# Order of the last two blocks in the second feed-forward layer: product(9) moved up, down products tile by tile

### What does this kernel compute?

```python
# x [16, 256, 512]; layer 0 (cross attention, MXFP8 feed-forward) and the
# scan-based mixture of layer 1 come first; then:
def _L1_ffn_ref(x, gate_up_packed, gate_up_scales, down_packed, down_scales):
    w_gu = _dequant_fp4(gate_up_packed, gate_up_scales, 128)     # [2*1408, 512]
    w_down = _dequant_fp4(down_packed, down_scales, 128)         # [512, 1408]
    gate_up = jnp.einsum('bsh,oh->bso', x, w_gu)
    gate, up = (gate_up[..., :I], gate_up[..., I:])
    h = jax.nn.silu(gate) * up
    y = jnp.einsum('bsi,hi->bsh', h, w_down)
    rms = jnp.sqrt(jnp.mean(y * y, axis=-1, keepdims=True) + 1e-6)
    return y / rms
x = x + jnp.tanh(g_ffn[1]) * _L1_ffn_ref(_layernorm(x), ...)
```

### What was edited?

Product(9) moves in VectorE's program from behind gate_group(10, 3) to behind up_group(10, 1). ScalarE's h3_high(9) moves ahead of up_part(10, 3) and silu3(10). GpSimd waits for product(9) before fp4_low(10). TensorE takes the down products of blocks 9 and 10 in another order: tiles 0 to 2 of block 9, tiles 0 to 2 of block 10, tile 3 of block 9, tile 3 of block 10.

```diff
@@ VectorE
                 if i < NSTEP:
                     gate_group(i, 1)
                     up_group(i, 1)
+                if i == NSTEP - 1:
+                    product(i - 1)
                 if i < NSTEP:
                     gate_group(i, 2)
                     up_group(i, 2)
                     gate_group(i, 3)
-                if i:
+                if i and i != NSTEP - 1:
                     product(i - 1)
@@ GpSimd
                 if i == NSTEP:
+                    pool.wait_ge(h3_ready, NSTEP - 1)
                     fp4_low(FB - 1)
                 add_parts(i - 1)
@@ ScalarE
+                if i == NSTEP - 1:
+                    h3_high(i - 1)
                 if i < NSTEP:
                     up_part(i, 3)
                     silu3(i)
-                if i:
+                if i and i != NSTEP - 1:
                     h3_high(i - 1)
@@ TensorE
-            def down3(i, half):
+            def down3(i, tiles):
...
-                for t in (range(NT // 2), range(NT // 2, NT))[half]:
+                for t in tiles:
...
-                if half and i < FB - 1:
+                if tiles[-1] == NT - 1 and i < FB - 1:
                     mm.then_inc(down3_done, 1)
...
-            for i in range(NSTEP + 2):
-                if i < NSTEP:
-                    products(i, (0, 1, 2, 3, 4, 5, 6, 7))
+            for i in range(NSTEP):
+                products(i, (0, 1, 2, 3, 4, 5, 6, 7))
                 if i >= 2:
-                    down3(i - 2, 0)
-                    down3(i - 2, 1)
+                    down3(i - 2, range(NT))
+            down3(NSTEP - 2, range(NT - 1))
+            down3(NSTEP - 1, range(NT - 1))
+            down3(NSTEP - 2, range(NT - 1, NT))
+            down3(NSTEP - 1, range(NT - 1, NT))
```

### Where does the old version spend its time?

How to read it: one execution, slowest core, us unless ns; L and a number is a source line. 1 busy time by engine, 2 the same in 40 slices (tenths; PEclk the granted TensorE clock), 3 DMA queues, 4 the chain that set the end, 5 groups by cost and what they waited for, 6 DMA issues and landing times.

```text
span 361.3 us, 4793 instructions; the slowest of 8 cores (358.7 to 361.3 us)
## 1 busy us (share of the span) xinstructions
PE 312.1 (86%) x1389; PEld 236.7 (66%) x1389; DVE 300.2 (83%) x547; ACT 230.2 (64%) x403; POOL 227.1 (63%) x241
## 2 busy tenths in 40 slices
PE   1799889978799999999999999999135999999982
PEld 1678667355577787777778777677113667878762
DVE  2868998888879999999999887947870899999873
ACT  1697868397677766878667767441433476777633
POOL 3677854668669998799888993545862123253443
PEclk9999997899899999999999999999755999999998
DMA  5994111110123434443411000200100012121003
GB/s 154 305 310 135 59 58 58 32 30 29 58 58 92 94 113 87 99 113 110 103 60 29 2 0 6 70 1 3 36 0 0 0 32 44 38 71 38 2 0 116
DMA packets 15186, 23.87 MB, mean 66 GB/s; under 512 B 2101, under 2 KB 5941, under 8 KB 15160
## 3 DMA queue, kind: packets, MB, share of 16 engines
q1 hardware_dynamic: 15160, 23.57, 23.5%
HBM read 22.51 MB, written 1.05 MB: 65 GB/s over the span
## 4 chain that ended last, share of the span: by engine, by line
PE 67%; DVE 13%; ACT 6%; POOL 6%; issue 5%; DMA 2%; SPq 0%; DVEq 0%; POOLq 0%
PE bank L65 41%; PE bank L1522 11%; PE bank L1407 8%; PE bank L1425 3%; DMA w_tiles<-in_w_tiles 2%; POOL rstd L1000 1%; DVE ln_stats L700 1%; DVE bank L599 1%; POOL x_residual L1011 1%; PE bank L1373 1%; POOL w_tiles L964 1%; ACT rounders L1144 1%; PE bank L1365 1%; ACT mx_weights_hi L1159 1%; PE bank L1355 1%
## 5 line engine op out<-in xcount | busy, mean ns | idle before, releaser
L964 POOL TENSOR_TENSOR w_tiles<-w_tiles,rounders 128x512 f32<-128x512 f32 x48 | 55.9, 1164 | 25.1 <-ACT rounders L1144 24.8
L65 PE MATMUL bank<-mx_weights_hi,xT_hi 128*128 128x512 f32 x128 | 54.6, 427 | 0.0
L65 PE MATMUL bank<-mx_weights_lo,xT_hi 128*128 128x512 f32 x128 | 51.0, 399 | 0.0
L65 PE MATMUL bank<-mx_weights_hi,xT_lo 128*128 128x512 f32 x128 | 50.9, 398 | 0.0
L1159 ACT ACTIVATE mx_weights_hi<-bank 128x512 fp32r<-128x512 f32 x48 | 28.6, 596 | 28.4 <-PE bank L1407 28.4
L990 POOL TENSOR_TENSOR up_sums<-up_sums,up_parts 128x512 f32<-128x512 f32 x11 | 14.3, 1301 | 48.7 <-DVE fp_words L674 35.7
L1139 ACT ACTIVATE rounders<-bank 128x512 bf16<-128x512 f32 x68 | 40.3, 593 | 6.9 <-DVE bank L632 6.7
L638 DVE SCALAR_TENSOR_TENSOR w_tiles<-rounders,bank 128x512 f32<-128x512 bf16 x48 | 32.6, 679 | 7.9 <-ACT rounders L1139 7.3
L966 POOL TENSOR_TENSOR w_tiles<-w_tiles,quad_scales 128x512 f32<-128x512 f32 x35 | 37.0, 1057 | 2.7
L65 PE MATMUL bank<-mx_weights_hi,hT_hi 128*128 128x512 f32 x88 | 35.6, 405 | 1.5 <-DVE hT_lo L762 1.5
L739 DVE SCALAR_TENSOR_TENSOR w_tiles<-bank,group_scales,w_tiles 128x512 f32<-128x512 f32 x33 | 24.6, 745 | 13.0 <-PE bank L1522 13.0
(11 more groups left out here) (178 smaller groups left out, 818.1 us busy)
## 6 DMA issues: line engine op xcount, KB each, us to landing
w_tiles<-in_w_tiles SPq DMA_DIRECT2D x48, 256.0 KB, 2.7
fp_words<-in_fp_packed SPq DMA_DIRECT2D x11, 192.0 KB, 2.7
fp_scales_bc<-in_fp_down_scales SPq DMA_DIRECT2D x11, 128.0 KB, 3.3
x_residual<-in_x SPq DMA_DIRECT2D x2, 512.0 KB, 6.7
ctx_tiles<-in_ctx SPq DMA_DIRECT2D x2, 512.0 KB, 9.6
ctx_transposed<-in_ctxT SPq DMA_DIRECT2D x2, 512.0 KB, 11.2
W_inT_sb<-in_W_inT SPq DMA_DIRECT2D x1, 1024.0 KB
W_outT_sb<-in_W_outT SPq DMA_DIRECT2D x1, 1024.0 KB
```

The source lines that it names most:

```text
L65: mm = pe.matmul(out, stationary[a], moving[b], start=first and n == 0, stop=last and n == 2)
L964: pool.tensor_tensor(v, v, A[:, n % NA], ALU.subtract).then_inc(unrounded, 1)
```

### How fast was the old version?

| | |
|---|---|
| median of 3 runs | 363.38 us (362.58 to 364.62) |
| profiled execution | 363.11 us, span of the slowest core 361.3 us |
| spans of the 8 cores | 358.7 to 361.3 us |
| PE busy | 312.1 us, 86% |
| DVE busy | 300.2 us, 83% |
| ACT busy | 230.2 us, 64% |
| POOL busy | 227.1 us, 63% |

### Did it help?

New time over old: 0.9958, so close to no change.

The changed kernel takes 361.86 us (median of 9 runs, 360.82 to 362.59), the kernel before 363.38 us beside it (9 runs, 362.28 to 364.62). The ratio is 0.9958, 95% interval 0.9937 to 0.9978: 0.42% faster. add_parts(9), the GpSimd sum just ahead of the change, starts at 341.80 us in the kernel before and at 342.73 us in the kernel after, both on core 3. To compare rows, 0.93 us has to be taken off those of after.

What follows compares the result with a forecast made beforehand. TensorE's late restart, held up by h3_low(9), then GpSimd and VectorE taking tiles one after another, set the end. An earlier restart and 12 matmuls instead of 15 save 1.65 us: 361.7 us, range 360.9 to 362.6.

Steps and rivals of the forecast that it cites:

- TensorE waits for the low part of block 9: TensorE ahead of block 9's down product: restarts at 348.22 us instead of 349.20, once h3_low(9) is through.
- The product of block 9: VectorE's product(9), moved behind up_group(10, 1): ends at 344.90 us, some 0.55 us after GpSimd's fp4_low(9).
- The low part of block 9 meets GpSimd in its turn: VectorE's h3_low(9) meets GpSimd's add_parts(10) and ends near 348.16 us, about 1.0 us sooner than 349.14.
- Block 10 is just in time: product(10), h3_high(10) and h3_low(10) follow by 350.2 us, just before TensorE has done nine matmuls of block 9.
- Three matmuls fewer ahead of the first tile, and the same pace after it: First finished tile after 12 matmuls instead of 15, at about 351.3 us instead of 352.93; then 5.93 us remain.
- The sum: Whole kernel: 1.65 us saved, 0.45%, giving 361.7 us.
- The way to a slower kernel: product(9), h3_low(9) and product(10) each lose 1.0 us to GpSimd; tile 3 ends everything at 364.1 us; slower: 0.04.
- slip free of the sum: VectorE's h3_low(9) does not meet GpSimd's add_parts(10): 0.5 us more saved; no chance of its own given.
- GpSimd's added wait: GpSimd's fp4_low(10) waits for product(9), so add_parts(10) runs from about 346.3 to 347.6 us.

### Why was the prediction right?

In this part the start of the step is the start of GpSimd's last sum for block 9, which comes just ahead of everything that the change touches. The stretch is the time from there to the end of the span, as a mean of eight cores in one profiled execution of each kernel. The low part of a block is the last of its operands that TensorE waits for; VectorE makes it.

**The cause, outright.** The kernel is 0.42% faster (361.86 us against 363.38) because the first finished token tile comes 1.65 us sooner, and every output after it keeps its pace. Two steps make that up. Moving the product of block 9 on VectorE, and with it the high part on ScalarE, ahead of the last block's remaining sums, without the new order of tiles, brings the first tile 0.99 us forward (362.72 us against 363.56 us on the same chip). Taking three tiles of block 9 and then three of block 10, with nothing else, brings it 0.67 us forward (stretch 0.65 us shorter on average, whole time 362.85 us, by itself not clear of noise). The sum is 1.66.

**TensorE waits for the low part of block 9.** Forecast: restart at 348.22 us instead of 349.20. Measured: 349.15 on a core that came to this step 0.93 us later, so 348.22. Its idle time ahead of block 9 fell from 1.52 to 0.52 us. The reason is in what stands behind VectorE's last sum. Before, the product (1.70 us), the high part (0.63) and the low part (0.69) followed it one after another, 3.00 us in all. After, the last sum ends 0.75 us later, but only the low part is left behind it, 1.28 us: 0.97 us gained.

**The product of block 9.** Forecast: it ends at 344.90, having waited a little for a GpSimd subtraction. Measured: 0.82 us long, ending at 344.91 on the scale of the kernel before (0.93 us taken off). Before, it stood beside GpSimd's last up sum and took 1.70 us instead of 0.68.

**The low part of block 9 meets GpSimd in its turn.** Forecast: it ends near 348.16 instead of 349.14. Measured 348.17, 1.36 us long. With the GpSimd sum held back until it was done it took 0.68 us, which shows that the meeting is what stretches it. Both long operations ended 0.55 us after the GpSimd operation they met. The Trainium skill, page "SBUF — State Buffer", section "SBUF: two separate sides", says that a VectorE operation with two SBUF inputs and a GpSimd operation that reads SBUF take a shared port pair by an exclusive lock, held for the whole instruction by whichever starts first. The traces here agree, with 1.36 us against 0.68 where the GpSimd operation had started first.

**Block 10 is just in time.** Forecast: its low part is through by 350.2, just before the nine matmuls of tiles 0 to 2 of block 9 are done. In the kernel after it ends at 351.09 (350.16 on the scale of before), and the tenth matmul starts at 351.33, with no idle time. How near the edge this is was shown by the run that held GpSimd's sum back: block 10's low part came 0.94 us later relative to the start of the step, TensorE waited 1.28 us ahead of it, and the stretch grew by 0.84 us although TensorE had restarted 0.67 us sooner.

**Three matmuls fewer ahead of the first tile, and the same pace after it.** Forecast: ready at 351.3 instead of 352.93, then 5.93 us to the end of the last output addition. Measured: the first square, with which the work on the first finished tile begins, starts 9.50 us after the start of the step instead of 11.15. The forecast's rate, 3.73 us for fifteen matmuls, would give 2.98 us for twelve and 351.2; they took 3.06 us, which fits the 351.3 that it wrote. From the first square to the last addition it is 5.9 us in all six kernels profiled, two of them with fifteen matmuls ahead of the first tile and four with twelve, one of these with a wait between. The last tile has room: from the start of its square to the end of its addition a tile needs 2.84 us when nothing stands in its way (352.96 to 355.80 for the first tile of the kernel before), and in the kernel after the last one has 3.16.

**The sum.** Forecast 1.65 us or 0.45%, 361.7 us; the stretch is 1.63 us shorter and the time 1.52 us. The difference between the two is smaller than the spread of the runs.

**What was feared didn't come.** The way to a slower kernel, with three operations held in full, named 364.1 us, a figure whose working it does not give. It needed 1.0 us lost in each of the product of block 9, its low part and the product of block 10; they lost 0.14 (0.82 against 0.68), 0.68 and nothing. Nor did the low part of block 9 slip free of the sum on any core: it took 1.35 or 1.36 us on all eight. That this would save 0.5 us more stays open, since the one run with a short low part freed it by making the GpSimd sum later.

**One part had no effect.** GpSimd's added wait for the product ahead of its last subtraction was taken as a term of the timing. Without it the kernel took 361.75 us and the stretch was 17.86 us, against 17.87 with it. VectorE's product did not have to wait for both GpSimd subtractions: it took 0.82 us as before, and the second subtraction grew from 1.30 to 1.75 us at no cost.

### What carries over to other kernels?

At the end of a pipeline look for when the first output tile is finished: if the steps after it run at a pace of their own, the matmuls of the last blocks can be ordered by output tile, with enough tiles of the one-but-last block in front to cover the making of the last block's operand. Here three tiles did, and no other split was run. An operation that many others wait for, here the product of the one-but-last block, belongs ahead of sums that have slack, even if those become later: here the sums became 0.75 us later and TensorE restarted 0.98 us sooner. An operation that is stretched by another engine is worth freeing only if that doesn't push a later link of the chain. With GpSimd's last sum held back, block 9's low part took half its time (0.68 us instead of 1.36), and the stretch to the end grew by 0.84 us.

### What did the runs show of the hardware?

A VectorE operation on two SBUF tensors that is held by a running GpSimd operation gets its turn when that one ends, even where another GpSimd operation follows right behind. I had expected it to wait for both. Two GpSimd subtractions that take 2.56 us back to back took 3.00 us when GpSimd did not wait for VectorE's product ahead of the second: the first kept its length, the product ended 0.55 us behind it, 0.82 us long, and the second took 1.75 us instead of 1.30. So the operation that came second was the long one each time, on either engine, and its extra time stands in the profile as busy time and not as idle. VectorE's sums that read one operand from PSUM took 0.74 us beside the same GpSimd operations, and 0.74 us also where GpSimd stood idle.

The last 18 us are far more regular than the rest. Within one profiled execution the stretch agrees within 0.13 us on the eight cores of the changed kernel, while the time at which they come to it differs by 6.05 us (336.68 to 342.73). That a change of 0.65 us is lost in the noise of the whole time (ratio 0.9984, interval to 1.0003) and plain in the stretch (18.85 against 19.50 us, no overlap of the ranges) comes from this. Each stretch is of one profiled execution; how it would differ from one execution to the next is not shown, but the changed kernel and the one without GpSimd's wait, which differ only in a wait that had no effect, have 17.87 and 17.86 us.
